# Graph attention over a sorted edge stream: node ends from a list of runs instead of counts, and twelve gathered columns of 32 taken by TensorE instead of eight

**Profile.** How to read it: one execution, slowest core, us unless ns; L and a number is a source line. 1 busy time by engine, 2 the same in 40 slices (tenths; PEclk the granted TensorE clock), 3 DMA queues, 4 the chain that set the end, 5 groups by cost and what they waited for, 6 DMA issues and landing times. The chain is left out here.

```text
span 4866.4 us, 49235 instructions
## 1 busy us (share of the span) xinstructions
PE 2820.1 (58%) x12445; PEld 2106.6 (43%) x12445; DVE 2884.0 (59%) x6864; ACT 1802.3 (37%) x3744; POOL 2231.2 (46%) x2218
## 2 busy tenths in 40 slices
PE   3646664465656656565656555656655565525775
PEld 2534543344444444444444444444443444413443
DVE  8847885354545555554645455545544554668885
ACT  3635655132323323232322232322322332205885
POOL 7766621345353544444453444443444344436530
PEclk8657676676777767676766676766666766666887
DMA  1111101011111111111111111111111111112101
GB/s 59 25 22 22 21 11 38 17 33 29 25 36 25 36 25 36 26 35 27 33 28 25 25 36 26 35 26 25 33 27 26 25 33 28 23 50 58 46 13 35
DMA packets 167467, 146.29 MB, mean 30 GB/s; under 512 B 72328, under 2 KB 134168, under 8 KB 166568
## 3 DMA queue, kind: packets, MB, share of 16 engines
q1 hardware_dynamic: 98448, 109.50, 7.1%
q0 software_dynamic: 68768, 34.45, 5.2%
HBM read 92.97 MB, written 50.82 MB: 30 GB/s over the span
## 5 line engine op out<-in xcount | busy, mean ns | idle before, releaser
L862 POOL DMA_INDIRECT es_got<-node_table,late x1632 | 1553.0, 952 | 1907.1 <-DVEq L1089 1429.8
L943 PE MATMUL es_pgot<-parts,es_pick 128*128 128x512 f32 x4352 | 1443.9, 475 | 937.3 <-issue 867.4
L943 PEld LDWEIGHTS es_pgot<-parts,es_pick 128*128 128x128 f32 x4352 | 993.0, 234 | 1271.7 <-issue 1081.8
L1028 DVE COPY_PREDICATED es_pgot<-es_bits,es_pgot 128x512 f32<-128x512 int32 (+4 forms) x1360 | 501.9, 369 | 1038.9 <-remote 760.8
L296 POOL DMA_INDIRECT fr_ring<-in_emb,fr_rows x384 | 456.8, 1190 | 207.0 <-issue 112.7
L962 PE MATMUL es_counts<-es_hot 128*128 128x128 bf16 x2176 | 197.2, 246 | 338.1 <-DVE es_hot L1052 227.2
L876 ACT ACTIVATE es_pick<-es_away,consts 128x512 fp32r<-128x512 f32 x544 | 347.6, 713 | 117.3 <-DMA es_away<-sorted_keys 72.6
L1051 DVE TENSOR_TENSOR es_hot<-es_iota,late 128x1024 bf16<-128x1024 f32 x272 | 331.6, 1219 | 34.2 <-DVE es_st L1091 25.7
L899 ACT ACTIVATE ex_hid<-ex_phid,weights 128x256 f32<-128x256 f32 x128 | 53.8, 471 | 797.3 <-PE ex_phid L950 726.2
L1052 DVE TENSOR_TENSOR es_hot<-es_iota,late 128x1024 bf16<-128x1024 f32 x272 | 330.0, 1213 | 0.0
L950 PE MATMUL ex_phid<-xc,weights 128*128 x1024 | 224.8, 374 | 179.4 <-issue 179.0
(11 more groups left out here) (348 smaller groups left out, 4170.4 us busy)
## 6 DMA issues: line engine op xcount, KB each, us to landing
es_away<-sorted_keys SPq DMA_DIRECT2D x136, 256.0 KB
es_got<-node_table,late POOLq DMA_INDIRECT x1632
edge_states<-es_st SPq DMA_DIRECT2D x68, 384.0 KB
expert_outputs<-ex_y SPq DMA_DIRECT2D x64, 256.0 KB
bk_y<-expert_outputs SPq DMA_DIRECT2D x8, 2048.0 KB
fr_ring<-in_emb,fr_rows POOLq DMA_INDIRECT x384
out_dram<-h SPq DMA_DIRECT2D x4, 1024.0 KB, 5.1
late<-in_edges SPq DMA_DIRECT2D x1, 2048.0 KB, 9.2
```

Of the source, the lines that this page charges most:

```text
L862: pool.indirect_dma_start(out=got[:, r, k, :], out_offset=None, in_=table_dram, in_offset=bass.IndirectOffsetOnAxis(ap=src[:, n, k:k + 1]. ...
L943: mm = pe.matmul(p_got[:, at], pick[:, r, q // 2, k, at * P:at * P + P], parts[:, part, k], start=(k == 0 and part == 0), stop=(k == BLOCK ...
L1028: ch.step(v.copy_predicated(at[:, :, 0:half], spread(bits[:, 2 * q:2 * q + 2, b], half), at[:, :, half:2 * half])); pause(dve, s_dve, ch.b ...
```

**Timings so far.**

| what | value |
|---|---|
| median of three runs | 4945.15 us |
| the three runs | 4945.15, 4855.46, 4955.3 us |
| the profiled execution | 4868.23 us, span 4866.4 us |
| TensorE's mean granted clock | 0.701 of full speed |
| busy share: PE, DVE, ACT, POOL | 58%, 59%, 37%, 46% |

**Task.**

```python
h = (x_flat @ W_gat).reshape(M, HEADS, NUM_EXPERTS)          # M = 16384, 4 heads, 4 experts
a_src = (h * att_src).sum(-1)
a_dst = (h * att_dst).sum(-1)
e = jax.nn.leaky_relu(a_src[src] + a_dst[dst], negative_slope=0.2)
e_max = jax.ops.segment_max(e, dst, num_segments=M)
ee = jnp.exp(e - e_max[dst])
denom = jax.ops.segment_sum(ee, dst, num_segments=M)
alpha = ee / (denom[dst] + 1e-16)
msg = h[src] * alpha[:, :, None]
agg = jax.ops.segment_sum(msg, dst, num_segments=M).reshape(M, HEADS * NUM_EXPERTS) + b_gat
```

**Change tried.**

- PC becomes 12 and GC 20: six pairs a chunk on TensorE (16 matmuls each, as before), 20 gathers on GpSimd, six takes on VectorE. Six PSUM banks let three pairs be in flight. Of the one-hot matrices there is one buffer for each four columns of a chunk (PICKS = 3) where there were two for each; ScalarE makes three a chunk, each after the last pair that read that buffer, and SP loads three rows of numbers a chunk instead of two.
- `count` is gone from VectorE and TensorE, as are the two tiles made ready for it in `front` (L607, L608).
- The end of each node comes from a list instead. Every sorted key slice has flags where a run starts. `listing(n)`, n = 0 to 13, stands in VectorE's turns of the first 14 chunks, between the state's scans and take 2: a scan and a multiply over 2176 columns, then 12 steps that shift the entries of the list down by powers of two (a tensor_scalar and three two-input operations on 128 x 2178 int16 each), and a last step. Those turns are written out in front of VectorE's loop.
- After the gathers of chunk 15 GpSimd stores the list to DRAM, and from chunk 16 on it fetches two (from chunk 44 on three) columns of the 128 node ends behind each burst with indirect transfers of 2 bytes a partition (`find`), 128 in all. The addresses come from a chain of small VectorE operations with five small TensorE matmuls in between, ahead of the first takes (`s_adr`).
- `join_runs` loses the prefix sum, the store of the ends and the fetch of a position; `node_end` is one operation at the end of the stream.

```diff
-PC = 8
+PC = 12
-BANKS = 4
+BANKS = 6
+PICKS = PC // 4
+SHIFTS = 12
+LIST_AT = 15
...
             for n in range(CHUNKS):
...
+                if n == LIST_AT:
+                    pool.wait_ge(s_list, 1)
+                    pool.dma_start(listed.bitcast(I16).rearrange("(p c) -> p c", p=P), moved[SHIFTS % 2]).then_inc(s_list_w, 16)
+                if n == LIST_AT + 1:
+                    pool.wait_ge(s_list_w, 16)
+                    pool.wait_ge(s_adr, 6)
+                if n > LIST_AT:
+                    count = 2 if n < CHUNKS - 24 else 3
+                    find(count)
+                    node += count
...
-            def pair(n, r, q, first=False):
+            def pair(n, q, first=False):
                 if q % 2 == 0:
-                    pause(pe, s_pick, n * 2 + q // 2 + 1, s_spent)
-                if not (first and q < 2):
-                    pause(pe, s_taken, n * PAIRS + q - 1, s_spent)
+                    pause(pe, s_pick, n * PICKS + q // 2 + 1, s_spent)
+                if not (first and q < BANKS // 2):
+                    pause(pe, s_taken, n * PAIRS + q - BANKS // 2 + 1, s_spent)
...
                     if r < pairs:
-                        pair(c + 1, 1 - r, 0)
+                        pair(c + 1, 0)
+                        pair(c + 1, 1)
                     if with_experts:
                         expert(c, 0)
                         expert(c, 1)
                     if r < pairs:
-                        pair(c + 1, 1 - r, 1)
-                    count(c, 0)
-                    count(c, 1)
+                        pair(c + 1, 2)
...
+                elif n <= SHIFTS:
+                    old, new, by = moved[(n - 1) % 2], moved[n % 2], 1 << (n - 1)
+                    late_ch.step(v.tensor_scalar(moves[0], old, n - 1, 1, ALU.logical_shift_right, ALU.bitwise_and)); late_ch.settle()
+                    late_ch.step(v.tensor_tensor(moves[1], moves[0], old, ALU.mult)); late_ch.settle()
+                    late_ch.step(v.tensor_tensor(new, old, moves[1], ALU.subtract)); late_ch.settle()
+                    left = 2 * WORDS - by
+                    if left > 0:
+                        late_ch.step(v.tensor_tensor(new[:, 0:left], new[:, 0:left], moves[1][:, by:], ALU.max)); late_ch.settle()
...
-                    count(c, 0)
-                    count(c, 1)
                     if r < takes:
                         sides(c + 1)
-                        take(c + 1, 1 - r, 0)
-                        take(c + 1, 1 - r, 1)
+                        for q in range(0, 2):
+                            take(c + 1, 1 - r, q)
...
-                    count(c, 2)
-                    count(c, 3)
+                    if listings is not None:
+                        listing(listings + r)
                     if r < takes:
-                        take(c + 1, 1 - r, 2)
-                        take(c + 1, 1 - r, 3)
+                        for q in range(2, PAIRS):
+                            take(c + 1, 1 - r, q)
                         scores(1 - r)
```

More of the change, by code:

```diff
@@ L856, in _, with find @@
                                     in_offset=bass.IndirectOffsetOnAxis(ap=mem["first"][:, 0:1].bitcast(U32), axis=0)).then_inc(s_row0, 16)
+            node = 0
+            def find(count):
+                for t in range(node, node + count):
+                    pool.indirect_dma_start(out=gone[:, t:t + 1], out_offset=None, in_=listed.bitcast(I16).rearrange("(n one) -> n one", one=1),
+                                            in_offset=bass.IndirectOffsetOnAxis(ap=at_node[:, t:t + 1].bitcast(U32), axis=0)).then_inc(s_gone, 16)
             for n in range(CHUNKS):
@@ L879, in ones @@
                 pause(act, s_act, nth * BLOCKS, s_spent)
-                a.activation(pick[:, r, half], pick[:, r, half], ACT.Relu, scale=-1.0, bias=C("ones")).then_inc(s_pick, 1)
+                a.activation(pick[:, g], pick[:, g], ACT.Relu, scale=-1.0, bias=C("ones")).then_inc(s_pick, 1)
             act.wait_ge(s_rows, 32)
[L883 to L887, removed]
@@ L922, in _ @@
             turn(ESLOTS // 2, False)
-            turn(ESLOTS // 2 + 1, False, 0)
+            turn(ESLOTS // 2 + 1, False, 1)
         @block.tensor
         def _(pe):
-            pe.wait_ge(s_first, 1)
-            pe.matmul(counts, hot[:, 0, 0, 0, :], hot[:, 0, 1, 0, :], start=True, stop=False, skip_group_check=True).then_inc(s_used, 2)
-            for b in range(5):
+            p_line, p_weight, p_prefix = p_hid[0:1, 0, 0:P], p_hid[:, 0, P:P + 1], p_hid[:, 0, P + 1:P + 2]
+            p_steps, p_node = p_hid[:, 1, 0:P], p_hid[:, 1, P:2 * P]
+            for b in range(-(-ROWS_T // P)):
                 n = min(P, ROWS_T - b * P)
@@ L957, in output @@
                 mm.then_inc(s_y_p, 1)
-            def count(c, n):
-                pause(pe, s_hot, c * HOTS + n + 1, s_spent)
-                for k in range(OH):
-                    mm = pe.matmul(counts, hot[:, n % 2, 0, k, :], hot[:, n % 2, 1, k, :], start=False, stop=False, skip_group_check=True)
-                mm.then_inc(s_used, 1)
             pe.wait_ge(s_turned, 2)
@@ L1003, in _ @@
             turn(ESLOTS // 2 + 1, False, 1)
-            pe.matmul(counts, hot[:, 0, 0, 0, :], mem["zeros"][:], start=False, stop=True, skip_group_check=True).then_inc(s_used, 1)
         @block.vector
@@ L1043, in _ @@
+            ch.step(v.tensor_copy(base[:, 3:4], p_prefix)); ch.settle()
+            ch.step(v.tensor_tensor_scan(steps[:, 1], steps[:, 1], steps[:, 0], base[:, 3:4], ALU.mult, ALU.add)); ch.settle()
+            dve.sem_inc(s_adr, 1)
+            dve.wait_ge(s_adr_p, 5)
+            ch.step(v.tensor_copy(at_node[:], p_node)); ch.settle()
+            dve.sem_inc(s_adr, 1)
             sides(0)
```

272 lines of the change are left out of this document (150 added, 122 removed).

**Estimate beforehand.** The quiet behind each gather burst was taken as the bound, set by TensorE more than VectorE. Terms -171 + 79 + 20 + 0 - 5 = -77 gave 4791 us by the profiled execution, 4815 us as forecast; range 4650 to 5030.

**After the run.** Change in run time: -4.8%.

The changed kernel takes 4656.94 us (median of 10 runs, 4647.78 to 4664.76), the kernel before 4948.04 us (10 runs, 4855.46 to 4972.02); the ratio is 0.952, with a 95% interval of 0.9481 to 0.956. Six of the ten runs of the kernel before were in a slower state, so this ratio is taken of the fast runs alone, where the two medians would give 0.941. The time lies in the stated range, near its lower end, and the sign is the forecast's; the size is not. Against its own profiled execution the forecast was -77 us, and the two profiled executions (4868.23 and 4652.64 us) differ by 216.

A forecast was written before the change was run, and what follows sets the result against it.

The forecast's parts named there:

- The bound: Chunk is gather burst plus quiet behind it; about 64 of 132 matmuls fit the burst, the quiet carries 68.
- Gathers and finds: GpSimd: 264 fewer gathers in waiting bursts, 128 finds more, each costed like a gather: 171 us less.
- TensorE's pairs in the quiet: 19 more pair matmuls in the quiet, counts and their wait gone: quiet 1.2 us longer, +79 us over 66.
- the rival of the lower level: TensorE stays at its lower clock in the quiet, pair matmuls at 0.40 us: 5110 us; chance 0.13.
- No wait of TensorE for VectorE: Sign of being right: in the quiets TensorE is busy throughout and does not wait for VectorE.
- Listing, the step that failed: VectorE's list work in 13 turns hides in burst idle time but slows GpSimd's gathers: +20 us, bounds 0 and 101.
- The first rival: VectorE's chain alone sets the quiet, which loses 1.2 us a chunk: 4660 us; chance 0.21.
- the 20 to 24 that were to show the forecast right: Sign of being right: GpSimd's 66 waits for VectorE's release last 20 to 24 us each.
- a sign of being wrong: A quiet under 20 us, which would point to VectorE's chain as what sets it.
- a price of up to 101 us: Listing's upper bound, if every two-input VectorE operation held GpSimd for its whole length; 20 us was taken.
- The third rival: TensorE's slow stretch has its own length, so shorter bursts gain nothing, or listing costs 101: 4910 us; chance 0.19.
- Start and end: First bursts and address chain: 0, bounds -10 and +20; store and fetch gone from `join_runs`: -5 us.

The follow-up runs named there:

- e1: Changed kernel with all 34 of VectorE's double turns written out instead of looped: 4475.84 us.
- e3: Kernel before with VectorE's 34 double turns written out, counts and 24 gathers kept: 4544.57 us.
- e2: Changed kernel without the listing's 12 shift steps, its first 14 turns still written out: 4690 us.
- e5: Changed kernel with VectorE's turns all written out, plus four unread filler operations on VectorE in each turn from 14 on: 4143.73 us.
- e8: Changed kernel with VectorE's turns all written out, plus one 3.9 us GpSimd pause ahead of gather 10 from chunk 16 on: 3912.43 us.
- e10: Changed kernel, loops kept, plus one 3.9 us GpSimd pause ahead of gather 10 from chunk 16 on: 4003.66 us, ratio 0.8311.
- e4: Changed kernel with TensorE's loop of 32 double turns written out, VectorE's loop kept: 4661.1 us.

**Why the prediction was right in sign and small in size.**

*The bound.* That about 64 matmuls fit in a burst and the quiet carries the rest held before the change, in e1 and e3 and in e2's first chunks (63, 63, 65, 64). In the changed kernel's loop it was 54, since VectorE, and with it the takes, crawled too.

*Gathers and finds.* 20 gathers take 24.8 us (1.25 each), and the finds cost 2.2 us a chunk by e2 and e1 where 3.0 were put down. This term held, as closely as these runs can tell.

*TensorE's pairs in the quiet.* For the 52 late chunks the forecast's terms are 52 x 4 = 208 gathers less, 128 finds more, -101 us, and 52 x 1.2 = +62: -38 us. Measured were -49. That the size came out is in part luck. A burst started 54 matmuls and not 60 to 64, so the quiet had more to carry than was priced, and the granted clock, 0.80 in the mean from 1474 to 4051 us against the 0.70 of the earlier trace rows, gave time back; the rival of the lower level did not come. "No wait of TensorE for VectorE" missed: it waited 204.3 us on L1048, and the quiet is carried by both. The earlier trace rows hinted at it: the reading of a TensorE "almost full" in the quiet took 16 us of one chunk, while in the other quiet shown it was busy 13.81 of 19.77 us, and VectorE 14.01.

*Listing, the step that failed.* It was priced at +20 us by what it does to GpSimd's gathers. The size was right: (1027 - 950) x 260 = 20 us; its make-up was not, as two gathers of a burst are held up and not seven. What it buys was left out altogether. Gathers that are held up leave a gap in their row, and TensorE starts 85 matmuls in the burst instead of 63: -5.0 to -5.8 us a chunk by e2, some -65 to -75 us over 13. That it is the gap that does this is concluded from e5 to e8, where fillers and plain pauses did the same. And the turns had to be written out for it, which the description of the change says and the forecast gave no price: by e1 against the changed kernel 3.9 us a chunk, -50 us over 13. Together with the -50 that the other terms (20 gathers, no finds, 1.2 us of quiet) give for 13 chunks that is -165 to -175, where -150 was measured; they overlap a little. With +20 replaced by these -115 to -125 the sum of -77 becomes -212 to -222, near the measured -216.

Two agreements in numbers say nothing for their steps. The first rival, VectorE's chain alone, had 4660 us, but by a quiet 1.2 us shorter in all 66 chunks; the late quiets grew instead, to about 23 us without their finds, and the gain came from the first chunks. And the 66 waits of 20.9 us lie in the 20 to 24 that were to show the forecast right, as the mean of quiets of 12 and of 24 us; the first kind was named as a sign of being wrong.

The page SBUF — State Buffer of the Trainium skill, section Who interferes with whom, was weighed for this step as a price of up to 101 us. The trace agrees with it in the list's first turn: beside the scan of 4.69 us (L1102, two inputs) one gather took 4.60 us and ended 0.7 us behind the scan. In the 12 shift turns a gather was at most 0.8 us longer, beside operations of 0.7 to 1.3 us, so the price stayed at 20 us and what decided was the gap's other side.

```profile
921.82 4.69 DVE L1102 TENSOR_TENSOR_SCAN es_spare<-late 128x2176 f32<-128x2176 bf16 x1
...
922.65 4.60 POOL L875 DMA_INDIRECT es_got<-node_table,late  x1 [0.30 <-issue]
```

*The third rival*, a slow stretch with a length of its own, is refuted by e8 to e10, where a pause in the middle of a burst raises the matmuls started in it from 54 to 63 without a pause to 108 to 119; in e8 the stretch ends 1.9 us after the gathers stop. Its guess that a loop's instructions are involved holds for VectorE alone. The profile's DMA queues show it: in the changed kernel, and then in e1,

```profile
q14 instruction: 196, 1.61, 0.1%
```

```profile
q14 instruction: 126, 1.03, 0.1%
```

so writing VectorE out took 70 packets of instructions away, although it made the code longer (216 to 118 from the kernel before to e3). That agrees with the Trainium skill, page Runtime: NRT & Kernel Launch, section Instruction fetch mechanics, by which a taken branch out of the window that is held makes the engine fetch the target first. TensorE's loop doesn't show this (e4: the same 196 on that queue, no change in time).

*Start and end* came to -4 and -12 us for 0 and -5.

*Left open.* By which path an unbroken row of indirect gathers holds up the instructions of TensorE and VectorE was not found. Loading TensorE's code again is not the likely one: the other queue of instructions, q8, has 35 packets in the whole run with its loop and 102 with the loop written out (e4), and it crawls in both. That a gap in the gathers cures it is shown; why it takes 1 to 2 us, and why a gap of 1.2 us early in the burst puts the crawl off by some 30 matmuls, is not. Every pause was a write by GpSimd; one in which it only waits was not run. Nor were pauses in the first 16 chunks, more than two in a burst, or places other than gathers 6, 10 and 12.

**What to carry to other kernels.**

Where an engine shows many short idle times put down to issue while another engine starts a long row of indirect transfers, break the row: one pause of 2.8 to 4.8 us in each burst of 25 to 30 us took 9 to 13 us off each chunk here. Price what an added piece of work does to the engines that it holds up, on both sides: the one that waits, and those that run because it waits. And look at how an edit is built, not only at what it adds: turns written out of a loop were worth some 300 us to the kernel before (e3) by themselves.

**What the hardware showed that was not expected.**

While GpSimd issues gathers 1.25 us apart, TensorE starts some 64 matmuls in a burst, of 24 gathers and of 20 alike (63 in the kernel before and in e1), most of them in its first 14 to 17 us, and then one in 1.4 to 2.8 us, until 1 to 4 us after the gathers pause; a pause of 2.8 us raised this to 114. VectorE in a loop showed the same from the middle of a burst on, one copy in 1.4 to 2.8 us, and in straight code ran its takes in one piece. A filler of 5 us a chunk on VectorE, whose result nobody reads (e5), made the kernel 330 us faster, while it lengthened the gathers by 1.3 us a burst; some 80 of the 330 can be the difference between the two runs, an estimate from their early chunks (39.8 and 38.3 us) over 52 chunks.
